# One-hot matrices with tokens in innermost pairs, in a two-layer transformer-like kernel

**Profile.** One profiled execution on the slowest core, in us unless ns is written; L12 is line 12 of the kernel. 1 busy time (PEld: TensorE's weight loads), 2 busy tenths in 40 slices (PEclk: granted clock), 3 DMA queues, 4 the chain that ended last, 5 costly groups with the idle time before them and its releaser, 6 DMA issues.

```text
span 3214.7 us, 72707 instructions
## 1 busy us (share of the span) xinstructions
PE 2900.5 (90%) x28718; PEld 2254.4 (70%) x28718; DVE 2166.0 (67%) x6645; ACT 1179.6 (37%) x2696; POOL 492.5 (15%) x645
## 2 busy tenths in 40 slices
PE   7999968999999999999999999757999847999997
PEld 5578657777777777777777776425666627999996
DVE  4245469888888888888888888436677645444443
ACT  0133222333333333333333333224555513555553
POOL 0366000000000000000000000011344222333332
PEclk9999969999999999999999999959999978999998
DMA  3122340101011010110101101110221121222223
GB/s 130 49 86 89 125 167 5 31 22 34 20 33 31 22 34 25 28 31 22 34 25 28 31 22 34 37 27 18 81 77 58 45 99 40 37 37 37 37 37 79
DMA packets 89666, 153.01 MB, mean 48 GB/s; under 512 B 17280, under 2 KB 72320, under 8 KB 86176
## 3 DMA queue, kind: packets, MB, share of 16 engines
q1 hardware_dynamic: 68736, 111.01, 11.8%
q0 software_dynamic: 20448, 37.32, 5.4%
q10 hardware_dynamic: 144, 0.03, 0.0%
HBM read 100.04 MB, written 52.46 MB: 47 GB/s over the span
## 4 chain that ended last, share of the span: by engine, by line
PE 54%; DVE 14%; DMA 9%; issue 4%; ACT 2%; SPq 2%; POOL 1%; POOLq 0%; DVEq 0%; ACTq 0%
PE ps L850 9%; PE ps L672 9%; PE ps L1810 8%; PE ps L1825 8%; PE ps L911 6%; DMA arena<-xw_scratch 5%; DMA xw_scratch<-arena 3%; DVE arena L815 3%; PE ps L833 2%; PE ps L884 2%; SPq L901 2%; DVE arena L842 1%; PE ps L1324 1%; PE ps L1220 1%; DVE arena L892 1%
## 5 line engine op out<-in xcount | busy, mean ns | idle before, releaser
L850 PE MATMUL ps<-arena 128*128 128x256 f32 x2048 | 552.8, 394 | 10.4 <-DVE arena L860 10.3
L672 PEld LDWEIGHTS ps<-arena 128*128 128x128 f32 x4096 | 539.3, 193 | 29.3 <-issue 2.2
L672 PE MATMUL ps<-arena 128*128 128x128 f32 x4096 | 542.4, 277 | 1.9 <-ACT arena L680 1.9
L850 PEld LDWEIGHTS ps<-arena 128*128 128x128 f32 x2048 | 356.9, 191 | 173.9 <-issue 121.0
L911 PE MATMUL ps<-arena 128*16 128x256 f32 x4096 | 285.3, 398 | 65.4 <-DVE arena L941 64.5
L680 ACT ACTIVATE arena<-ps 128x256 f32<-128x256 f32 x512 | 186.7, 380 | 350.9 <-PE ps L672 349.6
L815 DVE TENSOR_TENSOR arena<-arena 128x2048 f16<-128x2048 f16 x128 | 292.0, 2281 | 0.0
L1552 POOL MEMSET arena<- 128x3072 f32 x1 | 2.7, 2659 | 1742.0 <-PE ps L850 1742.0
L1810 PE MATMUL ps<-arena 128*128 128x128 f32 x2272 | 267.1, 276 | 0.7 <-DVE arena L1882 0.7
L1810 PEld LDWEIGHTS ps<-arena 128*128 128x128 f32 x2272 | 261.1, 193 | 1.2 <-DVE arena L1882 1.1
L1825 PE MATMUL ps<-arena 128*128 128x256 f32 x1136 | 256.8, 379 | 0.0
(11 more groups left out here) (272 smaller groups left out, 5004.1 us busy)
## 6 DMA issues: line engine op xcount, KB each, us to landing
xw_scratch<-arena SPq DMA_DIRECT2D x32, 512.0 KB, 2.6
arena<-xw_scratch SPq DMA_DIRECT2D x128, 128.0 KB, 4.1
arena<-in_W SPq DMA_DIRECT2D x16, 1024.0 KB, 5.2
arena<-ys_scratch SPq DMA_DIRECT2D x16, 512.0 KB, 8.7
x_scratch<-arena SPq DMA_DIRECT2D x64, 128.0 KB, 2.1
xn_scratch<-arena SPq DMA_DIRECT2D x32, 129.0 KB, 2.7
arena<-in_xT SPq DMA_DIRECT2D x8, 512.0 KB, 8.0
arena<-in_kinT SPq DMA_DIRECT2D x1, 4096.0 KB, 14.8
```

The lines of the kernel that those rows point to most:

```text
L672: m = e.matmul(bank(b)[:, 128 * i:128 * i + 128], kin[:, k, 2 * jp + i, :], xcT[:, k, 128 * blk:128 * blk + 128], start=(k == 0), stop=(k ...
L850: m = e.matmul(bank(7)[:, 0:256], G[blk % 2][:, j, :], kout[:, j, :], start=(j == 0), stop=(j == 31))
```

**Old kernel.**

| what | value |
|---|---|
| median of three | 3220.14 us |
| profiled execution | 3216.57 us, its span 3214.7 us |
| busy in the span: TensorE, VectorE, ScalarE, GpSimd | 2900.5, 2166.0, 1179.6, 492.5 us |
| mean granted TensorE clock | 0.957 of full speed |
| 560 to 1000 us: TensorE, VectorE, ScalarE busy | 428.32, 379.98, 154.35 us |
| 1000 to 1500 us: the same | 484.05, 429.66, 179.46 us |
| 1500 to 1980 us: the same | 466.60, 415.36, 170.44 us |

**Task.**

```python
def _L0_ffn_ref(inputs, gamma, beta, w_q, keys, key_in, key_out):   # h=8 heads, nk=64, k=8
    x = inputs.reshape(b * n, d)
    xn = (x - mu) * rsqrt(var + eps) * gamma + beta                 # over all tokens
    q = (xn @ w_q.T).reshape(b, n, 2, h, kd).transpose(2, 0, 1, 3, 4)
    sim = einsum('pbnhd,hkpd->pbnhk', q, keys)
    s, i = top_k(sim, k)
    all_scores = s[0][..., :, None] + s[1][..., None, :]            # k*k pairs
    all_idx = i[0][..., :, None] * nk + i[1][..., None, :]
    scores, pk = top_k(all_scores, k)
    idx = take_along_axis(all_idx, pk)                              # 64 of 4096 rows per token
    o = einsum('bnd,bnhkd->bnhk', inputs, key_in[idx])
    o = gelu(o) * softmax(scores)
    return einsum('bnhk,bnhkd->bnd', o, key_out[idx])
...
x = x + _L0_ffn_ref(_L0_cond_ref(x, cond, ...), ...)    # _L0_cond_ref: shared MLP + top-2 of 8 experts
x = x + _L1_ffn_ref(_L1_cond_ref(x, cond, ...), ...)    # LSTM over 256 steps; attention + top-2 of 8 experts
```

**Modification.** The 16 tokens of a group are split into 8 pairs, and the pair becomes the innermost axis: what was `[16 tokens, columns]` is now `[8, columns, 2]`, 16-bit elements as before. The iota is stored with every value twice, the token's own number is broadcast over the columns as a pair, and a matmul takes one token's columns by a step of two elements (4 bytes), as weights (`X`, `oh`) and as moving data (`Y12`, `bk`). The tensors have the same sizes, and the numbers of instructions and of elements in each are unchanged.

```diff
+        iot, cw, pcol = take(128, 2, dt=f16), take(4, 16, dt=f16), take(1)
+        def pairs(v, n):
+            return v.rearrange("p (t s) -> p t s", s=2).unsqueeze(2).to_broadcast([128, 8, n, 2])
+        def iota_pairs(n):
+            return iot[:, 0:n].unsqueeze(1).to_broadcast([128, 8, n, 2])
...
-            e.tensor_tensor(bk[:, g, :, 0], iok[:, 0:72].unsqueeze(1).to_broadcast([128, 16, 72]),
-                            bf[:, 1, 16 * g:16 * g + 16].unsqueeze(2).to_broadcast([128, 16, 72]), ALU.is_equal)
-            e.tensor_tensor(oh[:, g], iok.unsqueeze(1).to_broadcast([128, 16, 128]),
-                            bf[:, 0, 16 * g:16 * g + 16].unsqueeze(2).to_broadcast([128, 16, 128]), ALU.is_equal)
+            e.tensor_tensor(bk[:, g, 0], iota_pairs(72), pairs(bf[:, 1, 16 * g:16 * g + 16], 72), ALU.is_equal)
+            e.tensor_tensor(oh[:, g], iota_pairs(128), pairs(bf[:, 0, 16 * g:16 * g + 16], 128), ALU.is_equal)
-            e.tensor_tensor(bk[:, g, :, 1], bk[:, g, :, 0], cw[:, g].unsqueeze(2).to_broadcast([128, 16, 72]), ALU.mult
+            e.tensor_tensor(bk[:, g, 1], bk[:, g, 0], pairs(cw[:, g], 72), ALU.mult
-            e.tensor_scalar(bk[:, g, :, 0], bk[:, g, :, 0], pcol, None, ALU.mult).then_inc(iv, 1)
+            e.tensor_scalar(bk[:, g, 0], bk[:, g, 0], pcol, None, ALU.mult).then_inc(iv, 1)
...
-                m = e.matmul(bank(b)[:, 0:144], oh[:, g, c], bk[:, g, c].rearrange("p v n -> p (v n)"),
+                m = e.matmul(bank(b)[:, 0:144], oh[:, g, c // 2, :, c % 2], bk[:, g, :, c // 2, :, c % 2],
...
-        X = [take(16, 128, dt=f16) for _ in range(2)]
-        Y12 = [take(2, 16, 32, dt=f16) for _ in range(2)]
+        X = [take(8, 128, 2, dt=f16) for _ in range(2)]
+        Y12 = [take(2, 8, 64, dt=f16).rearrange("p i t (j s) -> p i t j s", s=2) for _ in range(2)]
...
-            e.tensor_tensor(Y12[b][:, 1], iok[:, 0:32].unsqueeze(1).to_broadcast([128, 16, 32]),
-                            R16[:, 1, t0:t0 + 16].unsqueeze(2).to_broadcast([128, 16, 32]), ALU.is_equal)
-            e.tensor_tensor(X[b], iok.unsqueeze(1).to_broadcast([128, 16, 128]),
-                            R16[:, 0, t0:t0 + 16].unsqueeze(2).to_broadcast([128, 16, 128]), ALU.is_equal)
+            e.tensor_tensor(Y12[b][:, 1], iota_pairs(32), pairs(R16[:, 1, t0:t0 + 16], 32), ALU.is_equal)
+            e.tensor_tensor(X[b], iota_pairs(128), pairs(R16[:, 0, t0:t0 + 16], 128), ALU.is_equal)
...
-            e.tensor_tensor(Y12[b][:, 0], Y12[b][:, 1], R16[:, 2, t0:t0 + 16].unsqueeze(2).to_broadcast([128, 16, 32]),
+            e.tensor_tensor(Y12[b][:, 0], Y12[b][:, 1], pairs(R16[:, 2, t0:t0 + 16], 32),
...
-            e.tensor_tensor(Y12[b][:, 1], Y12[b][:, 1], R16[:, 3, t0:t0 + 16].unsqueeze(2).to_broadcast([128, 16, 32]),
+            e.tensor_tensor(Y12[b][:, 1], Y12[b][:, 1], pairs(R16[:, 3, t0:t0 + 16], 32),
...
-                        m = e.matmul(bank(4 + half)[:, 32 * q:32 * q + 32], X[b][p0:p0 + 64, q],
-                                     Y12[b][p0:p0 + 64, i, q], start=(i == 0), stop=(i == 1))
+                        m = e.matmul(bank(4 + half)[:, 32 * q:32 * q + 32], X[b][p0:p0 + 64, q // 2, :, q % 2],
+                                     Y12[b][p0:p0 + 64, i, q // 2, :, q % 2], start=(i == 0), stop=(i == 1))
```

More of the change, by code:

```diff
@@ L78, in build @@
         tri, ones, i72 = take(128), take(128), take(72)
-        cw, pcol = take(4, 16, dt=f16), take(1)
-        iok = take(128, dt=f16)
+        iot, cw, pcol = take(128, 2, dt=f16), take(4, 16, dt=f16), take(1)
         route_at = arena.at
@@ L159, in invert_vector @@
                 e.wait_ge(s["ivc"], 64)
-            e.tensor_tensor(bk[:, g, :, 0], iok[:, 0:72].unsqueeze(1).to_broadcast([128, 16, 72]),
-                            bf[:, 1, 16 * g:16 * g + 16].unsqueeze(2).to_broadcast([128, 16, 72]), ALU.is_equal).then_inc(iv, 1)
-            e.tensor_tensor(oh[:, g], iok.unsqueeze(1).to_broadcast([128, 16, 128]),
-                            bf[:, 0, 16 * g:16 * g + 16].unsqueeze(2).to_broadcast([128, 16, 128]), ALU.is_equal)
+            e.tensor_tensor(bk[:, g, 0], iota_pairs(72), pairs(bf[:, 1, 16 * g:16 * g + 16], 72), ALU.is_equal).then_inc(iv, 1)
+            e.tensor_tensor(oh[:, g], iota_pairs(128), pairs(bf[:, 0, 16 * g:16 * g + 16], 128), ALU.is_equal)
             e.wait_ge(iv, v + 1)
-            e.tensor_tensor(bk[:, g, :, 1], bk[:, g, :, 0], cw[:, g].unsqueeze(2).to_broadcast([128, 16, 72]), ALU.mult
+            e.tensor_tensor(bk[:, g, 1], bk[:, g, 0], pairs(cw[:, g], 72), ALU.mult
                             ).then_inc(iv, 1)
             e.wait_ge(iv, v + 2)
-            e.tensor_scalar(bk[:, g, :, 0], bk[:, g, :, 0], pcol, None, ALU.mult).then_inc(iv, 1)
+            e.tensor_scalar(bk[:, g, 0], bk[:, g, 0], pcol, None, ALU.mult).then_inc(iv, 1)
         def invert_tensor(e, v0, g, b, oh, bk):
@@ L213, in build @@
         axs = [axs_[:, i] for i in range(NXA)]
-        a_oh = take_at(after_a + 8192, 4, 16, 128, dt=f16)
-        a_bk = take_at(after_a + 16384 + 14 * 256, 4 * 2 * 72 * 16, dt=f16).rearrange("p (g c v n) -> p g c v n", g=4, v=2, n=72)
+        a_oh = take_at(after_a + 8192, 4, 8, 256, dt=f16).rearrange("p g t (n s) -> p g t n s", s=2)
+        a_bk = take_at(after_a + 16384 + 14 * 256, 4 * 2 * 72 * 16, dt=f16).rearrange("p (g v t n s) -> p g v t n s", g=4, v=2, t=8, n=72)
         arena.at = base
@@ L554, in moe1_sync @@
             e.dma_start(i72, I["iota72"]).then_inc(s["tri"], 16)
-            e.dma_start(iok, I["iotaK"]).then_inc(s["ivc"], 16)
+            e.dma_start(iot, I["iota128"]).then_inc(s["ivc"], 16)
             e.dma_start(cw, I["cw"]).then_inc(s["ivc"], 16)
@@ L812, in onehot_vector @@
                 e.wait_ge(s["zv"], blk + 1)
-            e.tensor_tensor(Y12[b][:, 1], iok[:, 0:32].unsqueeze(1).to_broadcast([128, 16, 32]),
-                            R16[:, 1, t0:t0 + 16].unsqueeze(2).to_broadcast([128, 16, 32]), ALU.is_equal).then_inc(s["xy"], 1)
-            e.tensor_tensor(X[b], iok.unsqueeze(1).to_broadcast([128, 16, 128]),
-                            R16[:, 0, t0:t0 + 16].unsqueeze(2).to_broadcast([128, 16, 128]), ALU.is_equal)
+            e.tensor_tensor(Y12[b][:, 1], iota_pairs(32), pairs(R16[:, 1, t0:t0 + 16], 32), ALU.is_equal).then_inc(s["xy"], 1)
+            e.tensor_tensor(X[b], iota_pairs(128), pairs(R16[:, 0, t0:t0 + 16], 128), ALU.is_equal)
             e.wait_ge(s["xy"], 3 * n + 1)
-            e.tensor_tensor(Y12[b][:, 0], Y12[b][:, 1], R16[:, 2, t0:t0 + 16].unsqueeze(2).to_broadcast([128, 16, 32]),
+            e.tensor_tensor(Y12[b][:, 0], Y12[b][:, 1], pairs(R16[:, 2, t0:t0 + 16], 32),
                             ALU.mult).then_inc(s["xy"], 1)
             e.wait_ge(s["xy"], 3 * n + 2)
-            e.tensor_tensor(Y12[b][:, 1], Y12[b][:, 1], R16[:, 3, t0:t0 + 16].unsqueeze(2).to_broadcast([128, 16, 32]),
+            e.tensor_tensor(Y12[b][:, 1], Y12[b][:, 1], pairs(R16[:, 3, t0:t0 + 16], 32),
                             ALU.mult).then_inc(s["xy"], 1)
@@ L1742, in build @@
         q_bu, q_bf, q_w = take(2, 64, dt=u32), take(2, 64, dt=f16), take(3, 72)
-        q_oh, q_bk = take(4, 16, 128, dt=f16), take(4 * 2 * 72 * 16, dt=f16).rearrange("p (g c v n) -> p g c v n", g=4, v=2, n=72)
+        q_oh = take(4, 8, 256, dt=f16).rearrange("p g t (n s) -> p g t n s", s=2)
+        q_bk = take(4 * 2 * 72 * 16, dt=f16).rearrange("p (g v t n s) -> p g v t n s", g=4, v=2, t=8, n=72)
         assert arena.at <= WORDS - 16384
@@ L2091, in layout @@
         "iota8": np.tile(np.arange(8, dtype=np.float32), (128, 1)),
-        "iotaK": np.ascontiguousarray(np.broadcast_to(np.arange(128, dtype=np.float16)[None, :], (128, 128))),
+        "iota128": np.ascontiguousarray(np.broadcast_to(np.arange(128, dtype=np.float16)[None, :, None], (128, 128, 2))),
         "half": half,
```

**Predicted.** The prediction took TensorE to bound the product-key stage and the inversions to be nearer to serial; it summed 3220 - 30 (product-key stage) - 14 (inversions) = 3176 us, with 3152 to 3288 as the range.

**Outcome.** Run time went down by 2.4%.

The kernel takes 3141.06 us (3137.02 to 3143.49, four runs) against 3220.23 us (3212.91 to 3222.12, four runs): ratio 0.9757, 95% interval 0.9738 to 0.9776, 79 us less. The forecast had the side, but the time lies under its range (3176 us, 3152 to 3288).

A forecast was written before the change was run, and what follows sets the result against it.

The forecast's parts named there:

- the inversions: Two inversions of the expert lists: eight groups, each 2.3 us shorter on VectorE, give 18 us, of which 14 counted.
- the rate: One-hot compares on VectorE: at L753's 0.53 ns an element, 2281 ns becomes about 1220 and 679 about 415.
- TensorE bounds the steady part: Product-key stage: TensorE busy 1379 of 1420 us, so little of VectorE's about 239 us saving is on the path.
- dearer weight loads: TensorE's one-hot matmuls: 4-byte column spacing halves the load rate, costing 110 us, kernel near 3286 us; slower 0.28.
- the product-key stage's term: Stage from 476 to 2036 us: a faster VectorE gives back TensorE's waits for it, 33.7 + 11.2 us, counted as 30.
- the cut: Product-key stage: waits of 33.7 + 11.2 us counted as only 30, as the recurrence keeps its ScalarE and VectorE chain.

**Why the time fell further than forecast.**

**Main cause.** A 2048-element one-hot compare on VectorE went from 2281 to 1217 ns and the three 512-element operations of a group from 679-692 to 413-425 ns, and most of what that gave came through one place in each block of 128 tokens: the last of its four one-hot groups stands in VectorE's queue ahead of the addition whose result goes through DRAM to the LSTM's seeds. With the new order in that group alone the kernel took 3151.87 us, with the new order in the three others alone 3199.04, with it in none (and the inversions as changed) 3217.35, with it in all 3141.06.

**Right: the rate.** The forecast took the rate of another 16-bit operation with contiguous operands (683 ns for 1024 elements) and said about 1220 and 415 ns for the two sizes of one-hot compare. Measured: 1217 and 413. The Trainium skill, "VectorE: DVE Perf Modes", section "The perf-mode tier table", gives 1224 ns for a bf16 `tensor_tensor` of 2048 elements at its doubled rate and 2293 ns for an fp32 one at the single rate; the trace has 1217 and 2281 ns, both for a 16-bit type. The Trainium skill, "VectorE: DVE Perf Modes", section "What auto-detection actually checks", asks that every tensor be 16-bit with a step of plus or minus one; the trace agrees, as the 1217 ns came with an innermost run of two elements at step one in every operand.

**Right: TensorE bounds the steady part.** The forecast said that little of VectorE's saving would reach the time. VectorE's busy time fell by 242 us over the kernel (2166.0 to 1923.6), the kernel's time by 79, and from 1000 to 1500 us TensorE is now busy for 499.90 us.

**Did not happen: dearer weight loads.** The forecast's way to a slower kernel was that columns 4 bytes apart halve the weight loads' rate. The 64 loads of a group took 0.87 us after 0.86, and 7296 of these one-hot matmuls inside the stage are busy for 110.2 us after 110.0. The Trainium skill, "TensorE: Matmul & The Clock Gate", section "Weight-path perf modes", has the fast load read its four chunks of 32 columns packed or strided; the trace agrees for a step of two elements (0.87 us).

**Roughly right: the inversions.** Counted at 14 us, as matmuls there wait for VectorE; these waits fell from 29.2 to 14.7 us, the part up to the product-key stage got 7.4 us shorter and the part from that stage's last one-hot matmul to the second inversion's last matmul 9.9, together 17.3.

**Wrong: the product-key stage's term, 30 us counted, 62.3 measured** (10.1 in the ramp, 43.4 in the steady part, 8.8 in the tail). The failed step is the size of this term: the forecast took TensorE's waits for VectorE at two places as all that could come back, 33.7 us at the recurrence's matmuls and 11.2 at the one-hot matmuls, and cut them to 30, "as the recurrence keeps its own chain through ScalarE and VectorE". It was VectorE's one-hots that made this chain late. The chain of waits of the old kernel shows the last group ahead of the addition, then 2.6 us of writing to DRAM and 4.2 of reading back, then the seed. With the addition moved ahead of that group in the old kernel, and nothing made shorter, the time fell from 3219.48 to 3185.21 us. With the group 1.9 us shorter, TensorE has no wait left from 560 to 1920 us, where the old kernel had 38.7 us (28.2 + 10.0 + 0.5). The 10.0 us among them are matmuls with `key_out` that waited 0.4 us a block for VectorE to empty their PSUM bank, a row that the forecast left out (10.3 us over the whole stage); they too went when only the addition was moved. Without the cut, the two waits would have given 44.9 us and a sum of 3161 us, so the cut is a part of the miss and not all of it.

The steady part gave back the 40.9 us of waits that TensorE had in it (30.1 at the recurrence's matmuls for VectorE, 10.3 and 0.5) and 43.4 us of time. The ramp and the tail gave more than the waits: there the two waits that the forecast counted fell from 14.9 to 7.0 us, and the time by 18.9. In the ramp VectorE is the busy one: 23.75 of the 24 us from 476 to 500 us before, with TensorE's granted clock at 0.86 there, between its two levels. In the same window after (the stage starts 7.4 us earlier) VectorE is busy for 23.34 us, and the clock is 1.00, the upper level. What the clock gave of the ramp's 10.1 us and what the shorter operations gave directly was not taken apart, and neither were the tail's 8.8 us.

The range's low end, 3152 us, fell with this term: with 62.3 us for the stage instead of 30, the forecast's sum would have been 3220 - 62.3 - 14 = 3144 us, against 3141.06 measured.

**What to carry to other kernels.**

When a saturated engine waits a little once in each block, find which single operation of the other engine stands ahead of the wait, and follow it through DMA round trips too: here one group in four, made shorter alone, gave nearly all that the steady part had to gain. An engine's busy time does not say this: with only that group shorter VectorE was busy for 433 us in 500 and TensorE had no idle time, and with only the other three shorter VectorE was busy for 378 us and TensorE was idle for 16. For a 16-bit operation on two tensors it can pay to lay data out so that the innermost two elements are adjacent in every operand, even if the matmul that reads it must then step over every second element.

**What the runs showed of the hardware beyond that.**

VectorE's 16-bit one-hot operations ran at about 0.52 ns an element ((1217 - 413) ns over 1536 elements) with adjacent runs of only two elements, one operand repeating the same pair over all columns. With the same memory written one token at a time, and the iota read, in steps of 4 bytes, the 2048-element compare was 7% slower than the old kernel's, which wrote and read adjacent elements (2442 against 2281 ns); in both the token's number was one element repeated, and both ran at about half the new order's rate.
